# A state-space mixer with a routed linear layer: first tables, first masks and spare turns in the prologue, and the order of the last head

**Profile.** How to read it: one execution, slowest core, us unless ns; L and a number is a source line. 1 busy time by engine, 2 the same in 40 slices (tenths; PEclk the granted TensorE clock), 3 DMA queues, 4 the chain that set the end, 5 groups by cost and what they waited for, 6 DMA issues and landing times.

```text
span 1215.7 us, 22609 instructions
## 1 busy us (share of the span) xinstructions
PE 1187.7 (98%) x6568; PEld 1144.5 (94%) x6568; DVE 793.8 (65%) x2401; ACT 646.4 (53%) x1556; POOL 541.4 (45%) x517
## 2 busy tenths in 40 slices
PE   5799999999999999999999999999999999999998
PEld 4689999999999999999999999999999999999998
DVE  7876666666666666666666666666666666666563
ACT  5654655555464654655455464654655455464450
POOL 1363633535354353534535354353534536354331
PEclk8799999999999999999999999999999999999999
DMA  7333333423323333333423323332332423323310
GB/s 255 126 97 104 119 100 103 135 84 119 121 80 119 121 99 100 121 101 99 136 89 112 121 87 112 121 103 96 123 105 92 138 91 108 121 92 107 122 40 35
DMA packets 65861, 132.27 MB, mean 109 GB/s; under 512 B 6576, under 2 KB 40112, under 8 KB 65840
## 3 DMA queue, kind: packets, MB, share of 16 engines
q1 hardware_dynamic: 65840, 132.01, 33.9%
HBM read 89.82 MB, written 42.17 MB: 109 GB/s over the span
## 4 chain that ended last, share of the span: by engine, by line
PE 94%; DVE 3%; ACT 1%; DMA 1%; issue 0%; SPq 0%; DVEq 0%
PE ps_base L1000 66%; PE ps_base L1012 7%; PE ps_y L986 7%; PE ps_y L993 6%; PE ps_u L976 6%; DVE w_lo L740 1%; DMA w_words<-in_w_all_dram 1%; PE ps_h L1007 1%; PE ps_h L968 1%; DVE u_lo L745 0%; DVE state L766 0%; ACT ps_y L530 0%; DVE small L669 0%; ACT ps_y L529 0%; ACT y_hi L551 0%
## 5 line engine op out<-in xcount | busy, mean ns | idle before, releaser
L1000 PE MATMUL ps_base<-w_hi,y_hi 128*128 128x384 f32 x1512 | 521.7, 345 | 0.0
L1000 PE MATMUL ps_base<-w_lo,y_hi 128*128 128x384 f32 x1512 | 511.9, 339 | 0.0
L1000 PE MATMUL ps_base<-w_hi,y_lo 128*128 128x384 f32 x1512 | 511.3, 338 | 0.0
L292 POOL TENSOR_TENSOR s_lo<-state,s_hi 128x512 fp32r<-128x512 f32 x127 | 164.3, 1294 | 282.7 <-ACT s_hi L535 280.4
L1000 PEld LDWEIGHTS ps_base<-w_hi,y_hi 128*128 128x128 f32 x1512 | 284.0, 188 | 4.6
L1000 PEld LDWEIGHTS ps_base<-w_lo,y_hi 128*128 128x128 f32 x1512 | 284.2, 188 | 0.0
L1000 PEld LDWEIGHTS ps_base<-w_hi,y_lo 128*128 128x128 f32 x1512 | 284.2, 188 | 0.0
L298 POOL TENSOR_TENSOR y_lo<-ym,y_hi 128x512 fp32r<-128x512 f32 x63 | 84.8, 1347 | 315.9 <-ACT y_hi L551 315.9
L766 DVE TENSOR_TENSOR state<-state,ps_y 128x128 f32<-128x128 f32 x384 | 110.3, 287 | 148.2 <-ACT ps_y L530 146.2
L529 ACT ACTIVATE ps_y<-state,tab 64x128 f32<-64x128 f32 x384 | 139.7, 364 | 104.5 <-DVE state L766 100.8
L551 ACT ACTIVATE y_hi<-ym 128x512 fp32r<-128x512 f32 x128 | 78.8, 633 | 147.2 <-DVE ym L771 147.2
(11 more groups left out here) (150 smaller groups left out, 1622.4 us busy)
## 6 DMA issues: line engine op xcount, KB each, us to landing
xt_slot<-in_xt_dram SPq DMA_DIRECT2D x64, 512.0 KB, 3.8
slots<-in_x_dram SPq DMA_DIRECT2D x64, 512.0 KB, 3.5
out_dram<-slots SPq DMA_DIRECT2D x63, 512.0 KB, 2.9
tab_dram<-comb SPq DMA_DIRECT2D x64, 129.5 KB, 2.5
toep<-k_dram SPq DMA_DIRECT2D x64, 128.0 KB, 3.2
tab<-tab_dram SPq DMA_DIRECT2D x63, 129.5 KB, 3.3
w_words<-in_w_all_dram SPq DMA_DIRECT2D x8, 580.0 KB, 9.7
b_words<-in_b_dram SPq DMA_DIRECT2D x1, 512.0 KB, 14.0
```

Of the source, the lines that this page charges most:

```text
L292: engine.tensor_tensor(s_lo[:, a:b, :], state[:, a:b, :], s_hi[:, a:b, :].bitcast(F32), ALU.subtract).then_inc(s_lo_ready, 1)
L1000: mm = pe.matmul(ps_base[s][:, 0:SEG[s + 1] - SEG[s]], y[:, j % 2, c, :], w[:, c, SEG[s]:SEG[s + 1]], start=(c == 0 and n == 0), stop=(c = ...
```

**Old kernel.**

| what | value |
|---|---|
| median of 3 runs | 1217.07 us (1217.01 to 1217.52) |
| the profiled execution | 1217.46 us |
| its span | 1215.7 us |
| TensorE busy | 1187.7 us (98%) |
| VectorE busy | 793.8 us (65%) |
| ScalarE busy | 646.4 us (53%) |
| GpSimd busy | 541.4 us (45%) |
| TensorE's share of the chain that ended last | 94% |
| granted TensorE clock, mean | 0.989 |

**Reference program.**

```python
def cond(u, length, log_dt, C, log_A_real, A_imag, D):
    mask = (jnp.arange(L) < length[:, None]).astype(u.dtype)
    u_m = u * mask[:, None, :]
    dt = jnp.exp(log_dt)
    A = -jnp.exp(log_A_real) + 1j * A_imag
    dtA = A * dt[:, None]
    Cs = Cc * (jnp.exp(dtA) - 1.0) / A
    K = 2.0 * jnp.einsum('hn,hnl->hl', Cs, jnp.exp(dtA[:, :, None] * jnp.arange(L))).real
    y = irfft(rfft(u_m, n=2 * L) * rfft(K, n=2 * L), n=2 * L)[..., :L]
    return (y + u_m * D[:, None]) * mask[:, None, :]

def ffn(x, W_base, b_base, W_router, A, B):
    base = xf @ W_base.T + b_base
    rw, sel = jax.lax.top_k(xf @ W_router.T, 2)
    w = jnp.einsum('tk,tke->te', softmax(rw), one_hot(sel, 8))
    h = jnp.einsum('td,erd->ter', xf, A)
    return base + jnp.einsum('ter,te,eor->to', h, w, B) * 2.0

out = x + ffn(cond(x, lengths, ...))
```

**Patch.**

- The tables of the first group: their four products with a coefficient move from VectorE to ScalarE (`first_mults`); two subtractions stay on VectorE. `powers` of that group comes ahead of the exponential's steps on VectorE, and the first weight parts no longer stand ahead of the exponential and the sines on ScalarE.
- State steps 1 to 4 of head 0 are interleaved with the rest of the coefficient and table work, instead of all following it.
- On ScalarE one weight part is split before the first mask (six before); on VectorE none (three before). All others come after `low_y` of head 0.
- The masks are made by one instruction, not eight. `low_states` of head 0's second half moves from GpSimd to VectorE, and GpSimd's first `add_bias` to later. `b2_lo` is made after `route`.
- Tables go from `comb` into `tab` by one pair of DMAs on the chip; before, they were stored to DRAM and loaded again. This holds in all groups.
- TensorE gets 8, 4, 12, 6 and 16 further spare turns at five places. `input_product(1, 1)` and two turns come ahead of head 0's linear layer.
- In the last head the last products of output part 1 come ahead of the low-rank part.

```diff
 sync:
-            def load_tab(h, j):
-                sp.dma_start(tab[:, j, 0:TROW - 1], tab_source(h)).then_inc(tab_loaded[j], 16)
+            def load_tab(j):
+                odd, pair = j % 2, j // 2
+                for half in range(2):
+                    sp.dma_start(tab[N * half:N * (half + 1), j, 0:TROW - 1],
+                                 comb[N * odd:N * (odd + 1), half, pair, 0:TROW - 1]).then_inc(tab_loaded[j], 16)
...
             load_toep(0, 0)
-            store_tables(0)
+            sp.wait_ge(comb_ready, 1)
+            load_tab(1)
             load_toep(1, 1)
-            sp.wait_ge(tab_stored, 64)
-            for h in range(1, UNROLL - 1):
-                load_tab(h, h)
+            load_tab(2)
 gpsimd, in powers(engine, g):
-                engine.wait_ge(tab_stored, 64 * g)
+                engine.wait_ge(tab_loaded[UNROLL - 1], 32 * g)
 scalar:
+            def first_mults(of_re, of_im):
+                for dst, half, q in ((term_a, 0, of_re), (term_b, 1, of_im)):
+                    for pair in range(GP):
+                        act.activation(dst[:, pair, :], comb[:, half, pair, 0:NPOS], ACT.Copy,
+                                       scale=cur[:, q, pair:pair + 1]).then_inc(mults_ready, 1)
...
             split_u(0, 0, 16)
-            weight_high(0)
-            weight_high(1)
             group_decay(0)
...
-            split_g(0)
-            weight_high(2)
+            weight_high(0)
             act.wait_ge(early_tab, 5)
             first_state(0)
             cross_terms(0, 0, 1)
-            weight_high(3)
             cross_terms(0, 0, 2)
+            act.wait_ge(cur_whole, 1)
+            first_mults(2, 3)
+            cross_terms(0, 0, 3)
+            act.wait_ge(tab_chain, 2)
+            first_mults(3, 4)
+            cross_terms(0, 0, 4)
             split_state(0, 0)
...
+            split_u(1, 1, 16)
+            act.wait_ge(tab_loaded[1], 32)
+            split_g(1)
+            split_f(1)
+            split_y(0, 0, 0)
+            split_y(0, 0, 1)
+            weight_high(1)
+            first_state(1)
+            for c in range(1, 3):
+                weight_high(2 * c)
+                cross_terms(1, 1, c)
+                weight_high(2 * c + 1)
+            weight_high(NC - 2)
+            weight_high(NC - 1)
+            split_state(1, 0)
 vector:
+            split_u(0, 0)
+            dve.wait_ge(lens_in, 16)
+            dve.tensor_copy(len_rowf[:], len_row[:]).then_inc(lens_ready, 1)
+            powers(dve, 0)
             for n in range(EXP_STEPS):
...
+            dve.wait_ge(early_tab, 5)
+            state_step(0, 0, 1)
             stt(coef[:, 2, :], s[1], 2.0, inv, ALU.mult, ALU.mult, 1)
...
+            dve.tensor_copy(cur[:, 2:6, :], coef[:, 2:6, 0:GP]).then_inc(cur_whole, 1)
+            state_step(0, 0, 2)
+            dve.wait_ge(lens_ready, 1)
+            dve.tensor_tensor(mask_cols[:], len_rowf[:].unsqueeze(1).broadcast_to([P, NC, P]),
+                              chunk_pos[:].unsqueeze(2).broadcast_to([P, NC, P]), ALU.is_gt).then_inc(masks_ready, 1)
+            dve.wait_ge(mults_ready, 2 * GP)
+            dve.wait_ge(cur_whole, 1)
+            dve.tensor_tensor(f_re, term_a[:], term_b[:], ALU.subtract).then_inc(tab_chain, 2)
...
+            state_step(0, 0, 3)
+            split_k(0, k_bank0)
+            dve.wait_ge(mults_ready, 4 * GP)
+            dve.tensor_tensor(f_im, term_b[:], term_a[:], ALU.subtract).then_inc(tab_chain, 2)
...
+            own_power(dve, 0)
+            state_step(0, 0, 4)
+            low_states(dve, 0, 0)
+            for c in range(5, NV):
                 state_step(0, 0, c)
-                if c == 3:
-                    low_states(dve, 0, 0)
-                for k in range(2 * c - 2, min(2 * c, NC)):
-                    dve.tensor_scalar(mask_cols[:, k, :], len_rowf[:], chunk_pos[:, k:k + 1], None,
-                                      ALU.is_gt).then_inc(masks_ready, 1)
-            weight_low(0)
-            weight_low(1)
-            weight_low(2)
+            low_states(dve, 0, 1)
             split_u(1, 1)
+            split_g(1)
             mask_y(0, 0)
             mask_y(0, 1)
             low_y(dve, 0, 0, 0)
             low_y(dve, 0, 0, 1)
-            split_g(1)
-            for u in range(3, NC):
-                weight_low(u)
-            state_step(1, 1, 1)
-            state_step(1, 1, 2)
+            weight_low(0)
+            weight_low(1)
+            for c in range(1, 3):
+                state_step(1, 1, c)
+                weight_low(2 * c)
+                weight_low(2 * c + 1)
+            weight_low(NC - 2)
+            weight_low(NC - 1)
 tensor:
             keep_warm(WARM)
+            keep_warm(8)
             turn_g(0, 0, 16)
+            keep_warm(4)
             input_product(0, 0)
+            keep_warm(12)
...
             keep_warm(WARM)
+            turn_g(1, 1, 16)
             pe.wait_ge(k_ready, 2)
             pe.wait_ge(toep_loaded[0], 16)
             conv(0, 0, 0)
             conv(0, 0, 1)
+            input_product(1, 1)
+            turn_g(2, 2, 16)
+            keep_warm(6)
... head 0:
-                    turn_g(1, 1, 16)
...
-                    input_product(1, 1)
-                    turn_g(2, 2, 16)
...
                     first_linear(((y_hi, w_lo),), 0, range(NC))
+                    keep_warm(16, ps_y[1])
                     next_products()
... last head:
                     if not last:
                         linear(j, 0, range(HALF + 2, NC))
                         linear(j, 1, range(HALF, HALF + 2))
+                    else:
+                        linear(j, 1, range(HALF + 2, NC))
                 pe.wait_ge(hwt_lo_ready, i + 1)
...
                 lora(2)
                 lora(0)
...
-                else:
+                elif not last:
                     linear(j, 1, range(HALF + 2, NC))
                 lora(1)
```

More of the change, by code:

```diff
@@ L64, in s4d_lora_ffn @@
     WARM = 36
-    tab_dram = nc.dram_tensor("tab_dram", [H, P, TROW], F32, kind="Internal")
     k_dram = nc.dram_tensor("k_dram", [H, 2, KROW], F32, kind="Internal")
@@ L170, in s4d_lora_ffn @@
         lens_in = sem("lens_in")
+        lens_ready = sem("lens_ready")
+        mults_ready = sem("mults_ready")
         bias_in = sem("bias_in")
@@ L198, in s4d_lora_ffn @@
         early_tab = sem("early_tab")
+        cur_whole = sem("cur_whole")
         tab_chain = sem("tab_chain")
         comb_ready = sem("comb_ready")
-        tab_stored = sem("tab_stored")
         k_summed = sem("k_summed")
@@ L237, in s4d_lora_ffn @@
         out_ready = [sem(f"out_ready{s}") for s in range(3)]
-        def tab_source(h):
-            return tab_dram[h, :, 0:TROW - 1]
         def toeplitz_source(h):
@@ L261, in powers @@
             engine.wait_ge(powers_ready, 2 * g + 2)
[L263 to L276, removed]
-            engine.tensor_tensor(comb[:, 0, :, FCOL], comb[:, 0, :, FCOL], cur[:, 5, :], ALU.add).then_inc(taps_ready, 1)
[L278 to L285, removed]
@@ new lines, in table_step, with taps_table @@
+        def table_step(engine, g, n, ins):
+            ins.then_inc(tab_chain, 1)
+            engine.wait_ge(tab_chain, TAB_STEPS * g + n)
+        f_re, f_im = comb[:, 0, :, FCOL:FCOL + NPOS], comb[:, 1, :, FCOL:FCOL + NPOS]
+        def taps_table(engine, g):
+            engine.tensor_tensor(term_a[:], comb[:, 0, :, 0:NPOS], over_pairs(2), ALU.mult)
+            table_step(engine, g, 1, engine.tensor_tensor(term_b[:], comb[:, 1, :, 0:NPOS], over_pairs(3), ALU.mult))
+            table_step(engine, g, 2, engine.tensor_tensor(f_re, term_a[:], term_b[:], ALU.subtract))
+            engine.tensor_tensor(comb[:, 0, :, FCOL], comb[:, 0, :, FCOL], cur[:, 5, :], ALU.add).then_inc(taps_ready, 1)
@@ new lines, in imaginary_table, with own_power @@
+        def imaginary_table(engine, g):
+            engine.tensor_tensor(term_a[:], comb[:, 1, :, 0:NPOS], over_pairs(4), ALU.mult)
+            table_step(engine, g, 3, engine.tensor_tensor(term_b[:], comb[:, 0, :, 0:NPOS], over_pairs(3), ALU.mult))
+            table_step(engine, g, 4, engine.tensor_tensor(f_im, term_a[:], term_b[:], ALU.subtract))
+        def own_power(engine, g):
+            table_step(engine, g, 5, engine.tensor_tensor(comb[:, :, :, LAM_IM],
+                                                          comb[:, 1, :, P].unsqueeze(1).broadcast_to([P, 2, GP]),
+                                                          signs[:], ALU.mult))
@@ L324, in load_unit @@
                 sp.dma_start(unit_words(u), w_all[:, u, :]).then_inc(unit_in[u], 16)
[L326 to L332, removed]
             def store_k(g):
@@ L353, in _ @@
             sp.dma_start(bias_rows[:], bass.AP(b_base.tensor, 0, [[0, P], [1, O]])).then_inc(bias_in, 16)
+            sp.wait_ge(pad_stored, 16)
             store_k(0)
-            sp.wait_ge(pad_stored, 16)
             sp.wait_ge(k_stored, 32)
             load_toep(0, 0)
```

(121 more changed lines are left out.)

**Forecast.** TensorE was taken to bound the kernel from about 70 us on, VectorE's and ScalarE's order the prologue. Sum: 1217.07 - 4.8 (prologue) - 0.6 (last head) = 1211.7 us, range 1209.3 to 1214.2.

**After the run.** The kernel now needs 5.6% more time.

| | before | after |
|---|---|---|
| median | 1217.02 us | 1284.93 us (1283.82 to 1287.29, 5 runs) |
| ratio | | 1.056, 95% interval 1.0548 to 1.0571 |
| span of the profiled execution | 1215.7 us | 1283.2 us |
| TensorE busy | 1187.7 us (98%) | 1211.2 us (94%) |
| code packets on queue q14 | 11 | 76 |

A forecast was written before the change was run, and what follows sets the result against it.

The forecast's parts named there:

- TensorE is busy without a gap from 70 us on: Main stretch: TensorE at full clock, 64 heads take what their matmuls take; wins only before about 70 us and at the end.
- the rival named in the forecast: Prologue: late VectorE weight parts take 1.7 us each or more, head 1's states wait, clock falls; 1218 us; slower 0.02.
- The convolution of head 0 at 29.5 to 31 us: Prologue: states start about 4 us earlier; convolution moves from 32.61 to 29.5 to 31, limited by Toeplitz rows' landing, clock kept.
- The linear layer of head 0: Prologue: after the earlier convolution, head 0's linear layer starts about 5 to 6 us earlier.
- Eight late weight parts on VectorE: Prologue, after the first mask: eight at 1.3 to 1.5 us take 10.4 to 12, ending at 45 to 47 instead of 49.2.
- From the end of the weight parts to the low-rank part: Prologue: VectorE's work unchanged up to 66.66, so the low-rank part's end moves equally: 3.5 to 5.5 us, likeliest 4.8.
- The last head, 0.6 us.: Kernel's end: TensorE fills a 0.69 us wait, last products come without the linear ones between; gain 0.6 us.

**Why the prediction was wrong.**

The main cause of the 67.9 us is where the change put VectorE's loop in the code. It took ten VectorE instructions out of the prologue, and the loop of 289 instructions, which had lain on three blocks of 128 instructions, then lay on four, its first instruction at the end of a block. At each of its 13 turns back VectorE waited for two fetches of code, 2.7 to 2.9 us and 3.2 to 4.3 us, ahead of the first state step of a group of four heads; of these 6 to 7 us the kernel lost 5.5 on average, 71.1 us in all. It is shown by three pairs: one instruction without work added ahead of the loop brought the changed kernel from 1284.93 to 1214.75 us; 97 and 96 such instructions added to it gave 1246.4 and 1224.6 us; and 118 added to the kernel before brought that one from 1217.7 to 1296.0 us. The Trainium skill, page "Runtime: NRT & Kernel Launch", section "Instruction fetch mechanics", states that an engine's instruction memory is filled in blocks, and that a taken branch to a block that is no longer there has to wait for a DMA of it; the traces agree, with the gaps and five 8 KB packets per turn. It puts a block at 16 KiB (256 instructions) with two of them held, and on the size of a block the measurement decides otherwise for VectorE. By that rule the changed kernel's loop, whose first instruction stood alone at the end of a block, started at place 255 of 256 (from place 127 it would lie on two blocks and fetch nothing). With 97 more instructions ahead it would then have started at place 96 and ended at 385, on two blocks and without a fetch; it waited 3.5 us at every turn. The code packets point to 128 as well: the last two of a turn start 132 instructions of the loop apart in the changed kernel, and 125 apart with 97 more.

Step by step:

- **"TensorE is busy without a gap from 70 us on, so a change can only win ahead of that point and at the very end."** This step failed. The rows showed that TensorE had no gap there in the kernel before, and it was taken for granted that unchanged work would run unchanged, so the loss in the loop stood in the sum at nothing; the rival named in the forecast also lay in the prologue. The loop's work on VectorE was the same, its code place was not, and that cost 71.1 us.
- **The convolution of head 0 at 29.5 to 31 us, where the Toeplitz rows' landing is the limit, at full clock.** It began at 29.25 us, at full clock, a little ahead of the range. The states were done early enough, but the limit was another: the Toeplitz rows had landed at 28.7 us, and what TensorE waited for last was the next head's table, landed at 29.1, as that table's turn now stands ahead of the convolution. The linear layer of head 0 began at 33.85 instead of 39.99 us, 6.1 us earlier, where 5 to 6 were forecast.
- **Eight late weight parts on VectorE in 10.4 to 12 us, ended at 45 to 47.** 11.3 us, ended at 46.4. Right.
- **From the end of the weight parts to the low-rank part VectorE's work is the same, so the low-rank part comes earlier by the same amount, 4.8 us, and that is what the prologue is worth.** The size is right and the reason is not. The weight parts ended 2.8 us earlier (46.4 instead of 49.2), and an end at 45 to 47 could only have given 2.2 to 4.2; the low-rank part came 4.9 us earlier, at 61.72 instead of 66.66. The work between was not the same: two state steps of head 1 had gone ahead of the last weight parts, and VectorE's wait of 1.8 us for ScalarE ahead of the third was gone. That the sum's 4.8 agrees with 4.9 is luck. And not all of it was kept, which the forecast had not reckoned with. Head 0's turn of `hw` now waits until `b2_lo` is made, which ends 1.1 us behind `hw` itself; TensorE sits idle for 3.3 us, and then its clock falls to half. In the kernel before it fell too, after an idle 3.2 us, but at 59 to 63 us, over products behind which TensorE had to wait anyway; at 66.66 it was whole again. Now the half clock lies over the low-rank part and the products behind it. The kernel with one instruction more shows it in its table by stretch (start and end in us, then busy time of TensorE, of its weight loads, of VectorE, ScalarE and GpSimd; the last number but two is the granted clock, here down to 0.50):

```profile
56.00:60.00 4.00, 0.75 (x5) 0.38 (x3) 3.79 (x9) 0.00 (x0) 1.06 (x1) 1.00 0.00 0
60.00:64.00 4.00, 1.98 (x8) 1.84 (x8) 2.83 (x7) 3.02 (x8) 2.30 (x2) 0.68 0.00 0
64.00:68.00 4.00, 4.00 (x14) 3.90 (x13) 1.34 (x4) 1.47 (x2) 3.92 (x5) 0.50 0.01 2
```

  So the clock, at half from 15 to 18 us, was whole from 22 us up to this idle time and fell behind it. That the spare turns kept it up in the part before was not tried alone. What was left of the prologue's gain, read from the end of the early heads, is 3.4 us in the profile of the changed kernel and 1.7 us in that with one instruction more, whose profiled run was 0.85 us slower than the median; in the first the clock was whole again almost 3 us sooner.
- **The last head, 0.6 us.** The reordering took 1.0 us off up to VectorE's last sum (14.2 us instead of 15.2 for the last head). From that sum to the end of the span it then took 3.3 to 3.4 us instead of 2.5, so that 0.1 to 0.2 us stayed. The three last stores are now issued closer together; that they delay one another was not tried alone.

With the code's place put right the change is worth 2.5 us, 1217.23 to 1214.75 (0.2%, 95% interval 0.13% to 0.32%), where 5.4 us were forecast; the rest of the forecast's error, 70 us, is the fetch of code.

**What to carry to other kernels.**

In a program with a hardware loop, the prologue's instruction count on each engine is part of the loop's cost: look for waits without a releaser ("issue") as many as the loop turns back, and for packets on the instruction queue that grow with them, before looking for a cause in the data flow. A loop on an engine that others wait for should lie on as few blocks as it can; here VectorE's loop of 289 instructions was free of fetches with its start at places 0, 9 and 95 of a block of 128 (three blocks), and not at 96 and 127 (four), and one idle instruction ahead of it was the whole repair of the loss. These places hold for this program; that other loops fetch beyond three blocks was not tried. When a shorter prologue gives a longer kernel, shift the code by an instruction or two before taking the change back.

**What the runs showed of the hardware that was not expected.**

- A taken branch to code that isn't held kept VectorE waiting 2.7 to 3.1 us in these kernels; where the target is the last instruction of its block, the next block cost another 3.2 to 4.5 us right behind it. The target at place 96 of a block cost one wait of 3.5 to 3.8 us.
- ScalarE and GpSimd, with loops of 143 (145 in the kernel before) and 55 instructions, showed no such gap in any of these runs; their first record after the branch comes 0.1 to 0.3 us later.
- Some 100 waits that are already fulfilled are not free: 96 to 118 instructions of them put VectorE's first work at 12.5 to 14.6 us instead of 2.8 to 2.9 us, about 0.1 us each, and cost 9 to 11 us of the kernel's time. How much of that is the waits and how much the fetching of their code was not separated.
